# Ranking edges of a graph layer: owner rows and low digits read back from DRAM to all partitions instead of built by TensorE

## What was changed

The counting stage also writes the owner (as int16) and the low digit (as bf16) of every edge to a DRAM tensor `pairs`, in runs of 16 values of one partition and group. In the placing stage SyncE loads a group's values, 8 KB for each direction, to all 128 partitions (`near`, 2 MB in SBUF a group, double buffered). VectorE's comparison reads the owners from there and no longer from PSUM. ScalarE makes the transposed low one-hots itself, as Relu(1 - |digit - partition|) in two passes. The transposes, the spreading products and the tables `sel` and `block4` are gone. The clears of `bys`, which SyncE did in one go, are spread over the loop.

```diff
         oh_hi = s.sb("oh_hi", [P, 2, 2, NO, SG], BF16)
         tri = s.sb("tri", [P, P])
-        sel = s.sb("sel", [64, 8, P], BF16)
-        block4 = s.sb("block4", [64, 4, P], BF16)
+        minus = s.sb("minus", [P, 1])
+        pairs = nc.dram_tensor("pairs", [2, CT // SG, 2, P, SG], I16, kind="Internal").ap()
         base = s.sb("base", [P, 2, S.LN, NO])
...
+        pair = s.sb("pair", [P, 2, NG, 2, SG], I16)
+        pid = s.sb("pid", [P, 1], I32)
...
+            sp.wait_ge(s_pair, 1)
+            for d in range(2):
+                sp.dma_start(pairs[d].rearrange("g k p t -> p (g k) t"), pair[:, d].rearrange("p g k t -> p (g k) t")).then_inc(s_pairs, 16)
             sp.wait_ge(s_hc, 3)
             sp.dma_start(otile1, otile[1][:]).then_inc(s_pad, 16)
             sp.wait_ge(s_pad, 144)
+            sp.wait_ge(s_pairs, 32)
...
+            link(nc.gpsimd.iota(pid[:], pattern=[[0, 1]], base=0, channel_multiplier=1))
             link(nc.gpsimd.affine_select(out=tri[:], in_=k.ones[:], compare_op=ALU.is_gt, fill=0.0,
                                          base=0, pattern=[[-1, P]], channel_multiplier=1))
-            link(nc.gpsimd.memset(sel[:], 0.0))
-            for q in range(8):
-                for off in (0, 16):
-                    for t in range(4):
-                        link(nc.gpsimd.affine_select(out=sel[:, q, :], in_=sel[:, q, :], compare_op=ALU.not_equal, fill=1.0,
-                                                     base=-(q // 4 * 32 + off + q % 4 * 4 + t), pattern=[[0, P]], channel_multiplier=1))
-            link(nc.gpsimd.memset(block4[:], 0.0))
-            for r in range(0, 64, 4):
-                link(nc.gpsimd.affine_select(out=block4[:], in_=block4[:], compare_op=ALU.not_equal, fill=1.0,
-                                             base=-r, pattern=[[-1, 4], [0, P]], channel_multiplier=1))
...
             link(nc.vector.tensor_copy(own[:], raw[:]))
             link(nc.vector.tensor_scalar(raw[:], raw[:], P - 1, None, ALU.bitwise_and))
+            nc.vector.tensor_copy(pair[:, :, :, 0, :], own[:].rearrange("p d (g t) -> p d g t", t=SG))
+            nc.vector.tensor_copy(pair[:, :, :, 1, :].bitcast(BF16), raw[:].rearrange("p d (g t) -> p d g t", t=SG)).then_inc(s_pair, 1)
+            dve.wait_ge(s_prep, 2)
+            nc.vector.tensor_scalar(minus[:], pid[:], -1.0, None, ALU.mult)
             link(nc.vector.tensor_copy(piece[:, :, 0, :], raw[:]))
             link(nc.vector.tensor_tensor(piece[:, :, 1, :], own[:], raw[:], ALU.subtract))
...
         s = Scope(nc, ctx, "place")
         own_g = s.sb("own_g", [P, 2, 2, SG])
-        piece_g = s.sb("piece_g", [P, 2, P], BF16)
         rec = s.sb("rec", [P, 2, SG, REC])
-        rows = s.sb("rows", [64, 2, 4, P], BF16)
-        t_lo = s.sb("t_lo", [P, 2, LN, P], F16)
+        near = s.sb("near", [P, 2, 2, 2, P, SG], I16)
+        far = s.sb("far", [P, P, LN], F16)
+        t_lo = s.sb("t_lo", [P, 2, P, LN], F16)
         whole = s.sb("whole", [P, 2, LO])
         cur = s.sb("cur", [P, 2, 2, LO], F16)
-        junk = s.sb("junk", [P, 2, 4, P], BF16)
...
         def _(sp):
             rows_of = bys.rearrange("(p c) f -> p c f", p=P)
+
+            def load(g, par):
+                for d in range(2):
+                    sp.dma_start(near[:, par, d].rearrange("p k e t -> p (k e t)"),
+                                 bc(pairs[d, bass.ds(g, 1)].rearrange("g k p t -> (g k p t)"), 0, P)).then_inc(s_near[par], 16)
+
+            def clear(o):
+                _, at = nc.values_load_multi_w_load_instructions(
+                    tails[0:1, bass.ds(o, 1)], engines=[nc.sync.engine], min_val=0, max_val=NT - 2,
+                    skip_runtime_bounds_check_because="an owner's last tiles")
+                sp.wait_ge(s_clear, 16 * (o + 1))
+                sp.dma_start(rows_of[:, bass.ds(at[0], 2), :], bc(none[:], 1, 2)).then_inc(s_clear, 16)
+
+            load(0, 0)
+            load(1, 1)
             sp.wait_ge(s_none, 2)
             sp.dma_start(rows_of[:, NT - S.FREE:NT, :], bc(none[:], 1, S.FREE)).then_inc(s_clear, 16)
-            for o in range(0, NO, 7):
-                n = min(7, NO - o)
-                _, at = nc.values_load_multi_w_load_instructions(
-                    tails[0:1, o:o + n], engines=[nc.sync.engine], min_val=0, max_val=NT - 2,
-                    skip_runtime_bounds_check_because="an owner's last tiles")
-                for i, c in enumerate(at):
-                    sp.wait_ge(s_clear, 16 * (o + i + 1))
-                    sp.dma_start(rows_of[:, bass.ds(c, 2), :], bc(none[:], 1, 2)).then_inc(s_clear, 16)
+            with sp.Fori(0, NG // 2 - 1) as i:
+                for par in range(2):
+                    sp.wait_ge(s_eq, U * (2 * i + par + 1))
+                    sp.wait_ge(s_tlo, U * (2 * i + par + 1))
+                    load(2 * i + par + 2, par)
+                clear(i)
+            for o in range(NG // 2 - 1, NO):
+                clear(o)
             sp.wait_ge(s_clear, 16 * (NO + 1))
 
         @block.scalar
         def _(act):
             def stage(g, par):
-                nc.scalar.activation(own_g[:, par], own[:, :, bass.ds(g * SG, SG)], ACT.Copy)
-                nc.scalar.activation(piece_g[:, par, 0:4 * SG].rearrange("p (d a t) -> p d a t", d=2, a=2), piece[:, :, :, bass.ds(g * SG, SG)], ACT.Copy).then_inc(s_stage, 1)
-
-            def transposed(n, u):
-                act.wait_ge(s_tps, n + 1)
-                nc.scalar.activation(t_lo[:, u % 2], pT[:], ACT.Copy).then_inc(s_tlo, 1)
+                nc.scalar.activation(own_g[:, par], own[:, :, bass.ds(g * SG, SG)], ACT.Copy).then_inc(s_stage, 1)
+
+            def low_one_hots(n, u, par, turn):
+                c = u // 2 * LN
+                act.wait_ge(s_near[par], 32 * (turn + 1))
+                if not isinstance(n, int) or n >= 2:
+                    act.wait_ge(s_l, n - 1)
+                nc.scalar.activation(far[:], near[:, par, u % 2, 1, :, c:c + LN].bitcast(BF16), ACT.Abs, bias=minus[:]).then_inc(s_far, 1)
+                act.wait_ge(s_far, n + 1)
+                nc.scalar.activation(t_lo[:, u % 2], far[:], ACT.Relu, bias=1.0, scale=-1.0).then_inc(s_tlo, 1)
 
             def counters(d, n):
                 act.wait_ge(s_cnt[d], n + 1)
...
 
             act.wait_ge(s_addr, 1)
             stage(0, 0)
-            transposed(0, 0)
+            low_one_hots(0, 0, 0, 0)
             for d in range(2):
                 counters(d, 0)
...
                 for u in range(U):
                     if u < U - 1:
-                        transposed(U * g + u + 1, u + 1)
+                        low_one_hots(U * g + u + 1, u + 1, par, i)
                     elif more:
-                        transposed(U * g + U, 0)
+                        low_one_hots(U * g + U, 0, 1 - par, i + par)
                     counters(u % 2, 2 * g + u // 2 + 1)
...
         def _(pe):
-            def owner_rows(g, par):
-                pe.wait_ge(s_stage, g + 1)
-                pe.wait_ge(s_rows, g)
-                nc.tensor.transpose(pR[:, 0, :], piece_g[:, par, :], k.ident_b[:]).then_inc(s_rowp, 1)
-
-            def transposes(g, par, u):
-                pe.wait_ge(s_oh, g + 1)
-                pe.wait_ge(s_tlo, U * g + u)
-                for t in range(LN):
-                    last = nc.tensor.transpose(pT[:, t, :], oh_lo[:, par, u % 2, :, u // 2 * LN + t], k.ident_b[:])
-                last.then_inc(s_tps, 1)
-
-            def spread(g, par, u):
-                pe.wait_ge(s_rows, g + 1)
-                for b in range(2):
-                    pe.wait_ge(s_eq[b], U * g + u)
-                    nc.tensor.matmul(pB[b][:], sel[:, u % 2 * 4 + u // 2 * 2 + b, :], rows[:, par],
-                                     start=True, stop=True).then_inc(s_b[b], 1)
-
             def look_up(g, par, u):
                 d, n = u % 2, U * g + u
                 pe.wait_ge(s_tlo, n + 1)
...
                 pe.wait_ge(s_low[d], 2 * g + u // 2 + 1)
                 for t in range(LN):
                     for a in range(2):
-                        last = nc.tensor.matmul(pL[u % 2][:, t * NO:(t + 1) * NO], t_lo[:, u % 2, t, :], cur[:, d, a, t * NO:(t + 1) * NO],
+                        last = nc.tensor.matmul(pL[u % 2][:, t * NO:(t + 1) * NO], t_lo[:, u % 2, :, t], cur[:, d, a, t * NO:(t + 1) * NO],
                                                 start=(a == 0), stop=(a == 1))
                 last.then_inc(s_l, 1)
+                pe.wait_ge(s_oh, g + 1)
                 for t in range(LN):
                     c = u // 2 * LN + t
                     last = nc.tensor.matmul(pC[d][:, t * NO:(t + 1) * NO], oh_lo[:, par, d, :, c], oh_hi[:, par, d, :, c],
...
-            owner_rows(0, 0)
-            transposes(0, 0, 0)
-            spread(0, 0, 0)
 
             def body(g, par, i, more):
                 for u in range(U):
-                    if u < U - 1:
-                        transposes(g, par, u + 1)
```

(70 more changed lines are left out.)

## The computation

```python
row, col = src, dst
K, Q, V = (typed_linear(x, W, b, node_type) for W, b in ((Wk, bk), (Wq, bq), (Wv, bv)))
att, v = edge_msgs(K[row], Q[col], V[row], e1, e2)
att_i, v_i = edge_msgs(K[col], Q[row], V[col], e2, e1)
att, att_i = seg_softmax(att, col, n), seg_softmax(att_i, row, n)
agg = segment_sum(cat(v * att, e0), col) + segment_sum(cat(v_i * att_i, e0), row)
o = typed_linear(cat(agg, agg), Wa, ba, node_type)      # then + x, norms
```

## Where the time went without the edit

| | before |
|---|---|
| median time of three runs | 8981.71 us |
| the profiled execution: time, span | 8968.72 us, 8966.6 us |
| busy in the span | PE 5931.4, PEld 3843.7, DVE 6466.2, ACT 4500.7, POOL 5702.7 us |
| scatters of the placing stage (L813) | first start 729.2 us, last 2854.6 us |
| 1500 to 2500 us, busy | PE 674.33, PEld 463.63, DVE 947.28, ACT 410.20, POOL 758.03 us; granted clock 0.50, DMA share 0.03 |
| counting stage, one DVE subtraction over 3136 elements (L534) | 3.4 us |

### Its profile

One profiled execution on the slowest core, in us unless ns is written; L12 is line 12 of the kernel. 1 busy time (PEld: TensorE's weight loads), 2 busy tenths in 40 slices (PEclk: granted clock), 3 DMA queues, 4 the chain that ended last, 5 costly groups with the idle time before them and its releaser, 6 DMA issues. The chain is left out here.

```text
span 8966.6 us, 129743 instructions
## 1 busy us (share of the span) xinstructions
PE 5931.4 (66%) x30544; PEld 3843.7 (43%) x30545; DVE 6466.2 (72%) x13966; ACT 4500.7 (50%) x13471; POOL 5702.7 (64%) x5544
## 2 busy tenths in 40 slices
PE   4796666666664666766666766741677771399946
PEld 2684444444442333333333333321555551277734
DVE  2798999999996677777777777754666662688855
ACT  0003444444442566666666666641666661399933
POOL 6505777777776677777777777746777773133324
PEclk7655555555555888888888888875999996699965
DMA  4203000000001888888888888886999999599951
GB/s 164 77 0 123 3 3 3 3 3 3 3 3 34 264 282 281 281 283 282 283 283 281 283 281 282 282 210 207 393 389 389 388 388 102 150 280 280 280 177 56
DMA packets 1375394, 1740.24 MB, mean 194 GB/s; under 512 B 411295, under 2 KB 1178253, under 8 KB 1374829
## 3 DMA queue, kind: packets, MB, share of 16 engines
q1 hardware_dynamic: 873758, 827.37, 30.1%
q0 software_dynamic: 255392, 657.59, 23.4%
q10 hardware_dynamic: 246064, 253.61, 8.2%
HBM read 1092.74 MB, written 683.17 MB: 198 GB/s over the span
## 5 line engine op out<-in xcount | busy, mean ns | idle before, releaser
L813 POOL DMA_INDIRECT recs<-place_rec,place_addr x1568 | 1609.1, 1026 | 864.9 <-issue 515.6
L1106 PE MATMUL exch_pG<-exch_tab,exch_ohT 128*128 x3328 | 1671.0, 656 | 654.6 <-ACT exch_kc L1021 638.6
L965 POOL DMA_INDIRECT exch_row<-table,exch_of x1664 | 1676.3, 1007 | 561.1 <-issue 512.4
L1523 PE MATMUL sum_pS<-sum_row,sum_oh 128*128 128x260 f32 x6656 | 1647.1, 404 | 361.4 <-DVE edge_acc L1571 327.6
L1523 PEld LDWEIGHTS sum_pS<-sum_row,sum_oh 128*128 128x128 f32 x6656 | 1292.3, 199 | 715.8 <-DVE edge_acc L1571 401.9
L1106 PEld LDWEIGHTS exch_pG<-exch_tab,exch_ohT 128*128 128x128 f32 x3328 | 737.6, 233 | 1556.9 <-issue 1556.9
L1176 POOL DMA_INDIRECT bys<-sum_pb x960 | 941.4, 981 | 339.0 <-issue 283.0
L1539 ACT ACTIVATE sum_off<-kept_ramp,sum_neg 128x128 f32<-128x128 f32 x3328 | 1014.3, 387 | 0.0
L704 PE MATMUL place_pB<-place_rows,sort_sel 64*128 64x512 bf16 x784 | 464.2, 592 | 657.1 <-DVE place_junk L776 657.1
L776 DVE SCALAR_TENSOR_TENSOR place_junk<-place_pB,place_own_g,sort_tri 128x128 bf16<-128x128 f32 x3136 | 879.7, 346 | 15.7 <-issue 15.7
L1176 POOL DMA_INDIRECT bys<-exch_pb x624 | 655.4, 1050 | 256.2 <-issue 171.9
(11 more groups left out here) (279 smaller groups left out, 11416.8 us busy)
## 6 DMA issues: line engine op xcount, KB each, us to landing
spill<-exch_row SPq DMA_DIRECT2D x208, 1024.0 KB, 5.2
sum_row<-bys SPq DMA_DIRECT2D x208, 1024.0 KB
sum_row<-spill ACTq DMA_DIRECT2D x206, 1024.0 KB
mid<-exch_pb SPq DMA_DIRECT2D x208, 660.0 KB
sum_pb<-mid SPq DMA_DIRECT2D x192, 660.0 KB
exch_row<-table,exch_of POOLq DMA_INDIRECT x1664
recs<-place_rec,place_addr POOLq DMA_INDIRECT x1568
bys<-sum_pb POOLq DMA_INDIRECT x960
```

Source lines behind the costliest of these rows:

```text
L813: nc.gpsimd.indirect_dma_start(recs, bass.IndirectOffsetOnAxis(addr[:, par, 0, t:t + 1], 0), rec[:, par, t, :], None, bounds_check=last_sl ...
L965: nc.gpsimd.indirect_dma_start(row[q][:, t, TD:TD + S.TW], None, table, bass.IndirectOffsetOnAxis(of[q][:, t:t + 1], 0), bounds_check=last ...
L1106: nc.tensor.matmul(pG[t % 3][:, 0:GW], ohT[ring(j, 2)][:, t, :], flat[:, bass.ds(tiles[t] * GW, GW)], start=True, stop=True).then_inc(s_ga ...
L1523: last = nc.tensor.matmul(pS[j % SETS * HG + t // 2][:, 0:AW], oh[h][:, t, :], row[j][:, t, :], start=(t % 2 == 0), stop=(t % 2 == 1))
```

## A guess before measuring

The prediction took GpSimd's scatters to bound the placing stage and summed 8982 + 65 (scatter holds) + 10 (loads and ScalarE's passes) + 10 (counting-stage copies, first loads) = 9067 us. It predicted 9065 us, range 8980 to 9210.

## Timing with the edit

Slower: a run takes 4.0% more time than it did.

The kernel after took 9340.06 us (median of 8 runs, 9329.83 to 9354.48), the kernel before beside it 8982.9 us: a ratio of 1.0401 with a 95% interval of 1.0389 to 1.0413, 357 us more. The profiled execution has a span of 9331.9 us.

The account below looks back on a forecast made before the run.

Parts of the forecast that it names:

- GpSimd's scatters set the pace before, so removing TensorE's transposes and products buys nothing: Placing stage: GpSimd issues a scatter every 1.357 us, 21.7 us a group; TensorE's removed work lies under that, gaining nothing.
- GpSimd goes on setting the pace, and the 32 comparisons go on filling about 9 us of a group: Placing stage: GpSimd still the bound after the change; VectorE's owner comparisons priced at 32 x 0.28 = 9 us a group.
- VectorE is 95% busy, the slack is some 1 us a group, and beyond it each 1 us costs 98 us: Placing stage: VectorE can take some 1 us more a group free; each further 1 us costs 98 us over 98 groups.
- Comparisons with both operands in SBUF hold GpSimd's scatters, 45 to 85 us: Placing stage: scatters wait out VectorE's SBUF comparisons, 0.9 us a group, about 85 us, or 45 with a shorter instruction.
- The 2 MB of loads a group can delay a scatter's completion: Placing stage: loads of about 7.5 us a group may delay scatters, on which ScalarE already waits 1.3 us a group.
- ScalarE gets two passes where it had one; 10 us for both delays: Placing stage: two ScalarE passes of about 1.0 us replace one; with the loads' delay, 10 us as the likely part.
- The counting stage grows by 6 us: Counting stage: two added copies of 3136 elements cost 6 us; the first loads add some 4 us.

## Looking back

### Why the prediction had the direction but not the size

The main cause: VectorE's comparison of an edge's owner with the owners of its column reads its first operand at a stride of 32 bytes in the loaded tile, one int16 out of every 16, and that makes it dearer by a third. Alone on an idle chip, comparisons of 128 elements follow each other every 0.361 us in this form, and every 0.271 us from PSUM or from a packed SBUF tile; in the kernel after they do so every 0.37 us. With 32 of them VectorE's work for a group of 16 edge columns went from 20.6 to 23.5 us, more than the 21.7 us in which GpSimd, whose 16 scatters had set the pace, gets through a group. The group went from 21.7 to 25.4 us, 3.65 us more: 2.9 us are this work, and 0.7 us are longer waits of VectorE.

Two kernels bear on it. With the owners spread by TensorE and compared from PSUM as before, and the loads and ScalarE's two passes over the digits kept, the kernel took 9053.84 us instead of 9340.06: 286 of the 357 us. Of the 3.0 us a group between these two, 2.9 are VectorE's busy time; but its loads also start earlier in the group, so it isn't the comparison alone that differs. With the owners copied by ScalarE to a packed tile first, the comparison fell to 345 ns and the kernel still took 9331.92 us: the copy reads the same stride, took 2.07 us four times a group, and ScalarE with its waits then filled 25.1 of 25.3 us.

- *GpSimd's scatters set the pace before, so removing TensorE's transposes and products buys nothing.* The rows of before bear the first half out: GpSimd never waited for VectorE from 1500 to 2500 us. TensorE's busy time in these 1000 us fell from 674 to 308 us and the kernel got slower, but no run took this work away and changed nothing else, so the second half stays an argument.
- *GpSimd goes on setting the pace, and the 32 comparisons go on filling about 9 us of a group.* This is the step that failed. The prediction priced the comparison at the 0.28 us of its old form, although its first operand moved from a packed PSUM tile to a strided SBUF tile. They fill 32 x 0.37 = 11.9 us, GpSimd waits 3.8 us a group for VectorE's addresses, and VectorE sets the pace. The sum had no term for it, and the range ended 130 us below the result.
- *VectorE is 95% busy, the slack is some 1 us a group, and beyond it each 1 us costs 98 us.* The slack was too large. By this rule 2.9 us more of work would have cost 1.8 us a group, some 175 us; the group grew by 3.65 us. VectorE's idle time didn't shrink but grew, from 1.1 to 1.9 us a group. Groups of the kernel after in which it doesn't wait for ScalarE's counters take 24.2 us, 0.7 us more than its work, so at most about half of the 1.1 us could be used.
- *Comparisons with both operands in SBUF hold GpSimd's scatters, 45 to 85 us.* The hold exists, at the lower end: with the mask read from PSUM the mean scatter went back from 1042 to 1029 ns and the kernel took 9294.02 us, 46 us less. VectorE's work stayed the same; what got shorter is ScalarE's wait for scatters, 1.5 to 1.1 us a group, and behind it VectorE's wait for ScalarE's counters, 1.2 to 0.8 us. The Trainium skill, page "SBUF — State Buffer", section "Who interferes with whom", says that a VectorE instruction with two SBUF inputs contends with a GpSimd instruction that reads SBUF. The trace of the kernel before agrees: a scatter that started during a one-hot comparison of two SBUF operands took 1.77 us where 0.97 is usual. The 13 ns above agree as well.
- *The 2 MB of loads a group can delay a scatter's completion.* It depends on when they are issued. In the kernel after SyncE issues a group's load beside the group's last scatter, and ScalarE, which waits for that scatter, goes on some 5 us after it ended on GpSimd, where it is 1.3 us in the kernel before. Added to the kernel before, with the load in the middle of the group, the loads left it at 1.3 us and the time at a ratio of 1.0006 (0.9997 to 1.0015). With every load of the kernel after done twice it took 9334.52 us, no more than without. Groups of the kernel after with such a wait take 26.4 us, the others 24.2. An estimate from these: without the late completions a group would take 24.2 instead of 25.4 us, some 115 of the 357 us. (0.5 us of these 1.2 had stood in the kernel before as well, as waits behind its scatters.) No run moved these loads alone, so this share isn't shown.
- *ScalarE gets two passes where it had one; 10 us for both delays.* Too small by a factor of some six, even without late completions. With the digits alone made by ScalarE a group took 22.35 us against 21.71, 63 us over the kernel, and VectorE's wait for ScalarE's counters rose from 0.5 to 1.1 us a group. The passes, 1.14 and 1.06 us against 1.02, stand ahead of the counters in ScalarE's order. TensorE's weight loads of the one-hots, 167 ns against 124, lie in the same chain, and the two weren't separated.
- *The counting stage grows by 6 us.* The two copies did cost about that: with them in and GpSimd's table-building kept, the placing stage's first matmul started at 704.1 us, where it was 698.9. In the kernel after it started at 694.8 us, for some 80 table-building instructions of GpSimd went. Without them beside, VectorE's first one-hot comparisons took 1.22 us each; with them it is 1.30, in the kernel before and in two that have the copies. The prediction had no term for that gain.

The Trainium skill, page "SBUF — State Buffer", in the note on cachelines in the section "Door 1: The DMA port swizzle", says that SBUF lines are 16 bytes and that each access to a new line pays. The measured 0.361 against 0.271 us agrees in direction, and at 32 bytes every element is on a line of its own; no comparison here used a stride between 4 and 32 bytes, so where the price begins isn't shown. The Trainium skill, page "Vector Engine (DVE) Microarchitecture Reference", section "Points that are easy to get wrong", says that this kind of instruction runs at half throughput with two SBUF sources that aren't bf16. The runs don't bear that out for the comparison with accumulator used here: packed int16 with an f32 mask in SBUF took 0.271 us, the same as from PSUM and as two packed bf16 operands.

What stays open: how much of the 357 us the late completions of the scatters cost, for which the kernel after would have to run with its loads issued in the middle of a group; why doubling the loads didn't lengthen them; and the price of the stride inside the kernel with nothing else changed. A packed layout written straight to DRAM, which would take the stride away without giving ScalarE the work, wasn't tried.

### What to carry to other kernels

Before moving an operand to another memory, price the instruction again in its new form: place, type and stride of each operand, on the engine that has the least slack, here VectorE with at most 1 us in 21.7. The layout in which a broadcast from DRAM is convenient to store (16 values of a partition side by side) is paid for at every read; store in the order in which the busiest engine reads. A load costs little or much by what it meets: 2 MB in the middle of a group cost nothing that could be seen, and beside the last scatters, for which another engine waits, their completion came some 4 us later. Ask at which moment a buffer comes free and what else is in flight then. Idle time of an engine isn't slack as long as it is spent waiting for others in its own chain. Work moved to an engine that is idle half of the time still costs what it adds ahead of the instructions that others wait for.

### What the runs showed of the hardware

- VectorE's comparison with accumulator over 128 elements: 0.27 us from start to start from PSUM, packed SBUF int16, packed f32 or packed bf16, with the mask in SBUF (packed int16 was timed with the mask in PSUM too, 0.27 us); 0.361 us for int16 at a stride of 32 bytes, 0.348 us for f32 at 64 bytes. The stride adds about 0.7 ns an element.
- ScalarE seems to pay for it too: a pass over 1024 elements took 1.14 us where 8 neighbours of 2 bytes are read together, and 2.07 us where each read is 32 bytes from the last. The two passes differ in function and output type as well.
- TensorE's load of 128x128 f16 weights took 124 ns from packed columns and 167 ns at a stride of 16 bytes.
- A 2 MB load kept the DMA engines full for about 6 us (shares of 0.93 to 1.02). Issued beside the last of 16 indirect scatters, the scatter's waiter went on some 5 us after it ended on GpSimd; issued 13 us before its end, 1.25 us after. A second 2 MB load right behind the first (DMA share of the stage 0.45) changed nothing measurable.
- TensorE's granted clock was 0.50 in the stage (its lower level, 1.2 GHz) before and after, though its busy time was halved.
